# A gated block with routed experts: expert numbers kept in registers, expert transposes a pair ahead, a reordered first batch of rows, and the last down tile in two halves

**Profile.** How to read it: one execution, slowest core, us unless ns; L and a number is a source line. 1 busy time by engine, 2 the same in 40 slices (tenths; PEclk the granted TensorE clock), 3 DMA queues, 4 the chain that set the end, 5 groups by cost and what they waited for, 6 DMA issues and landing times.

```text
span 309.7 us, 4368 instructions
## 1 busy us (share of the span) xinstructions
PE 293.3 (95%) x1512; PEld 245.6 (79%) x1512; DVE 201.0 (65%) x443; ACT 138.1 (45%) x227; POOL 71.7 (23%) x73
## 2 busy tenths in 40 slices
PE   4899999999999999999997999699999999999994
PEld 4889878888788888888887777488788888888883
DVE  4764288899899997977777975432667524542531
ACT  1466564597595011776665444445832211211200
POOL 5519000178500202000004444200063222112000
PEclk9999999999999999999999999989999999999999
DMA  6939960000730362040008769822264424232200
GB/s 205 375 126 323 394 244 0 0 2 2 239 128 2 81 195 69 2 135 0 2 0 323 245 196 286 282 90 103 98 204 153 159 69 135 70 109 94 70 34 34
DMA packets 20618, 40.88 MB, mean 132 GB/s; under 512 B 3025, under 2 KB 5121, under 8 KB 20594
## 3 DMA queue, kind: packets, MB, share of 16 engines
q1 hardware_dynamic: 17458, 32.15, 30.3%
q0 software_dynamic: 3136, 8.43, 9.0%
HBM read 27.97 MB, written 12.61 MB: 131 GB/s over the span
## 4 chain that ended last, share of the span: by engine, by line
PE 71%; ACT 9%; DVE 9%; DMA 5%; SPq 4%; issue 3%; DVEq 0%; ACTq 0%
PE bank L1137 19%; PE bank L1139 19%; PE bank L1138 19%; ACT act_junk L543 7%; PE bank L1244 5%; PE bank L1291 3%; PE bank L1253 3%; DMA s<-w_gate_t 3%; SPq L312 2%; DMA slot_y<-y_sb 2%; DVE s L979 2%; DVE work L915 1%; DVE top L916 1%; PE bank L1236 1%; PE bank L1303 1%
## 5 line engine op out<-in xcount | busy, mean ns | idle before, releaser
L1137 PE MATMUL bank<-w_high,xnT_high 128*128 128x512 f32 (+2 forms) x192 | 71.8, 374 | 1.7 <-DVE xnT_low L724 1.0
L1139 PE MATMUL bank<-w_high,xnT_low 128*128 128x512 f32 (+2 forms) x192 | 71.5, 372 | 0.0
L1138 PE MATMUL bank<-w_low,xnT_high 128*128 128x512 f32 (+2 forms) x192 | 71.5, 372 | 0.0
L543 ACT ACTIVATE act_junk<-mag_rows,cur 128x1376 bf16<-128x1376 f32 x25 | 36.1, 1442 | 14.9 <-DVE cur L909 8.7
L1137 PEld LDWEIGHTS bank<-w_high,xnT_high 128*128 128x128 f32 x192 | 36.0, 188 | 8.2 <-DVE xnT_low L724 1.6
L1138 PEld LDWEIGHTS bank<-w_low,xnT_high 128*128 128x128 f32 x192 | 36.1, 188 | 5.7
L1139 PEld LDWEIGHTS bank<-w_high,xnT_low 128*128 128x128 f32 x192 | 36.0, 188 | 5.5
L1137 PE MATMUL bank<-w_high,sdT_high 128*128 128x512 f32 (+1 forms) x88 | 35.1, 399 | 0.0
L1139 PE MATMUL bank<-w_high,sdT_low 128*128 128x512 f32 (+1 forms) x88 | 34.7, 394 | 0.0
L1138 PE MATMUL bank<-w_low,sdT_high 128*128 128x512 f32 (+1 forms) x88 | 34.6, 393 | 0.0
L1113 DVE TENSOR_TENSOR y_sb<-mix_g,bank 128x512 f32<-128x512 f32 x8 | 5.5, 688 | 40.8 <-PE bank L1139 40.1
(11 more groups left out here) (208 smaller groups left out, 512.4 us busy)
## 6 DMA issues: line engine op xcount, KB each, us to landing
slot_y<-y_sb SPq DMA_DIRECT2D x1, 4096.0 KB, 16.7
slot_y<-y_sb SPq DMA_DIRECT2D x16, 256.0 KB, 2.6
s<-w_gate_t SPq DMA_DIRECT2D x2, 1024.0 KB, 12.2
xn_rows<-mag_rows SPq DMA_DIRECT2D x1, 2048.0 KB, 8.6
w_raw<-w_up_t SPq DMA_DIRECT2D x2, 1024.0 KB, 7.2
w<-expert_w SPq DMA_DIRECT2D x4, 512.0 KB, 3.9
w_more<-expert_w SPq DMA_DIRECT2D x4, 512.0 KB, 4.7
w_raw<-w_down_t SPq DMA_DIRECT2D x2, 1024.0 KB, 7.4
```

Source lines behind the costliest of these rows:

```text
L543: nc.scalar.activation(act_junk[:], mag[:, i, :], ACT.Sign, bias=cur[h][:, 0, i:i + 1], scale=-1.0, accum_out=signs[h][:, i:i + 1]).then_i ...
L1137: TE.matmul(dst, stat_high, mov_high, start=first, stop=False)
L1138: TE.matmul(dst, stat_high, mov_low, start=False, stop=False)
L1139: return TE.matmul(dst, stat_low, mov_high, start=False, stop=last)
```

**Starting point.**

| what | before |
|---|---|
| median of 3 runs | 311.65 us (310.71 to 312.40) |
| the profiled execution: its time, its span | 311.48 us, 309.7 us |
| TensorE matmul busy | 293.3 us, 95% |
| VectorE, ScalarE, GpSimd busy | 201.0, 138.1, 71.7 us |
| share of the chain that ended last, by engine | PE 71%, ACT 9%, DVE 9%, DMA 5%, SyncE's queue 4%, issue 3% |
| TensorE busy, 155 to 165 us, 165 to 175, 175 to 185, 185 to 195, 195 to 205, 205 to 215 | 8.33, 9.34, 9.34, 9.56, 6.92, 10.00 us |
| mean granted clock, 195 to 205 us (in the five others) | 0.83 (1.00) |
| DMA share in those six stretches | 0.16, 0.95, 0.60, 0.87, 0.67, 0.27 |

**Computes.**

```python
xn = layernorm(x)                                # x: 4 x 256 x 512, so 1024 rows
s = silu(xn @ w_gate.T)                          # I = 1376 columns
s[the 688 smallest |s| of each row] = 0          # K_FACTOR 0.5
s = (s * (xn @ w_up.T)) @ w_down.T
logits = xn @ router_w + router_b                # 16 experts, 4 groups
scores = softmax(logits) + router_bias           # best 2 groups, then best 2 experts
y = sum over experts e of gate[e] * ((silu(xn @ w1[e] + b1[e]) * (xn @ w2[e] + b2[e])) @ w3[e] + b3[e])
z = silu(xn @ sw1 + sb1) * (xn @ sw2 + sb2) @ sw3 + sb3
out = x + s * silu(y + z)
```

**Patch.** SyncE reads the 16 experts' numbers once into registers, ahead of the slots, and serves slot by slot: w3, store of y, then w1/w2. TensorE transposes the first pair before the last tile of the up product, and each later pair one pair ahead, between the h products, all unrolled and into two banks of its own; ScalarE's copies follow. VectorE's first slots stand elsewhere among the last steps of the search. In the first batch, ScalarE makes the first rows' high part after one weight piece in place of four, two of the four low pieces move from GpSimd to VectorE, and the first gate unit has a bank of its own. The last down tile is done as two halves of 256 columns, each finished and stored by itself. The warm-up has 12 matmuls in place of 14.

```diff
-    GATE_SPLITS = 1 + HC + NP_ - 1
+    GATE_HIGHS = 1 + HC + NP_ - 1
+    GATE_SPLITS = 1 + HC // 2 + NP_ - 1
...
-    BAD_BANK = 6
-    WARM = 14
+    BAD_BANKS = (6, 0)
+    XG_BANKS = (6, 7)
+    WARM = 12
...
+        gate_bank = lambda n: bank[(n - 1) % NP_ if n else 5]
         DOWN_BANKS, Z_BANKS = (3, 6), (7, 4)
+        LAST_BANKS = (6, 5)
...
+            def load_w12(e, slot):
+                sp.dma_start(w12_slots[slot], expert_w12[bass.ds(e * P, P), :]).then_inc(w12_loaded[slot], 16)
+
+            def load_w3(e, b):
+                sp.dma_start(w3[:, b, :], expert_w3[bass.ds(e * P, P), :]).then_inc(w3_loaded[b], 16)
+
+            def next_w12(e, slot, there):
+                with sp.If(e == there):
+                    sp.sem_inc(w12_loaded[slot], 16)
+                with sp.If(e != there):
+                    load_w12(e, slot)
+
+            def next_w3(e, b, there):
+                with sp.If(e == there):
+                    sp.sem_inc(w3_loaded[b], 16)
+                with sp.If(e != there):
+                    load_w3(e, b)
...
+            experts = [expert_of(j) for j in range(FULL)]
             for b in range(2):
-                load_w12(b, b)
+                load_w12(experts[b], b)
             for b in range(2):
-                load_w3(b, b)
+                load_w3(experts[b], b)
             sp.wait_ge(S["up_psum"], 4 * NP_)
             for b in range(2):
-                load_w12(2 + b, 2 + b)
+                load_w12(experts[2 + b], 2 + b)
...
-            for b in range(2):
-                sp.wait_ge(S["h_psum"], b + 1)
-                load_w12(b + 4, b, expert_of(b))
-            load_down_part(2)
-            load_down_part(3)
-            for p in range(1, FULL_PAIRS):
-                serve_pair(p, p % 2, None if p + 2 < FULL_PAIRS else n_extra > p + 2 - FULL_PAIRS)
+            for j in range(FULL):
+                if j >= 2:
+                    sp.wait_ge(S["y_psum"], j - 1)
+                    next_w3(experts[j], j % 2, experts[j - 2])
+                    sp.wait_ge(S["y_ready"], j - 1)
+                    store_y(j - 2, j % 2)
+                if j + 4 < FULL:
+                    sp.wait_ge(S["h_psum"], j + 1)
+                    next_w12(experts[j + 4], j % 4, experts[j])
+                else:
+                    with sp.If(n_extra > (j + 4 - FULL) // 2):
+                        sp.wait_ge(S["h_psum"], j + 1)
+                        next_w12(expert_of(j + 4), j % 4, experts[j])
+                if j == 1:
+                    load_down_part(2)
+                    load_down_part(3)
...
+            for half in range(2):
+                cols = slice(half * (BANK // 2), (half + 1) * (BANK // 2))
+                sp.wait_ge(S["o_ready"], NT + half)
+                sp.dma_start(out[(NT - 1) * P:NT * P, cols], o_sb[:, 1, cols]).then_inc(out_stored[1], 16)
             for b in range(2):
-                sp.wait_ge(out_stored[b], 16 * (NT // 2))
+                sp.wait_ge(out_stored[b], 16 * (NT // 2 + b))
...
-            for k in range(HC):
+            for k in range(HC // 2):
                 low_piece(wg_raw, LAST, k + 2, slice(k, k + 1))
+            pool.wait_ge(S["xn_ready"], NT)
...
             act.wait_ge(gate_w_loaded[LAST], 16)
-            for k in range(HC):
+            high_piece(wg_raw, LAST, slice(0, 1))
+            transposed_high(0)
+            for k in range(1, HC):
                 high_piece(wg_raw, LAST, slice(k, k + 1))
-            for t in range(HALF):
+            for t in range(1, HALF):
...
             def copy_xgT(j, b):
                 act.wait_ge(S["xgT_psum"], j + 1)
-                nc.scalar.activation(xgT[:, b, :], bank[b][:], ACT.Copy).then_inc(S["xgT_ready"], 1)
+                nc.scalar.activation(xgT[:, b, :], bank[XG_BANKS[b]][:], ACT.Copy).then_inc(S["xgT_ready"], 1)
+
+            for n in range(ROUNDS):
+                if n == ROUNDS - 1:
+                    for b in range(2):
+                        copy_xgT(b, b)
+                count_tiles(1, n)
...
+            for p in range(FULL_PAIRS):
+                for b in range(2):
+                    j = p * 2 + b
+                    if p >= 1:
+                        copy_y(j - 2, b, None if p == 1 else p * 16 - 16)
+                    silu_h(j, b)
+                    if p + 1 < FULL_PAIRS:
+                        copy_xgT(j + 2, b)
+                    if p >= 3:
+                        high_down(j - 6)
...
             normalise(0)
-            for t in range(HALF):
+            transposed_low(0)
+            a, b = PIECES[LAST]
+            for k in range(HC // 2, HC):
+                dve.wait_ge(S["w_high_ready"], k + 2)
+                V.tensor_tensor(proj(w_low)[:, k, a:b], wg_raw[:, k, a:b], proj(w_high)[:, k, a:b].bitcast(F32),
+                                ALU.subtract).then_inc(S["w_late_split"], 1)
+            for t in range(1, HALF):
...
-            def largest_counted(h, i):
+            def largest_counted(h, i, between=lambda: None):
 
                 step(V.scalar_tensor_tensor(work[:], mag[:, i, :], low[h][:, 0, i:i + 1], mag[:, i, :], ALU.is_le, ALU.mult))
+                between()
                 step(V.max(top8[:, i, :], work[:]))
...
-            for i in range(HALF):
-                largest_counted(1, i)
-                mul_h(i, i % 2)
+            largest_counted(1, 0)
+            mul_h(0, 0)
+            largest_counted(1, 1, lambda: mul_h(1, 1))
+            largest_counted(1, 2, lambda: mul_h(2, 0))
+            mul_h(3, 1)
+            largest_counted(1, 3)
+            mul_h(4, 0)
             exact_threshold(1)
-            mul_h(4, 0)
             check_cut(1)
...
+            def finish_last():
+
+                b = (NT - 1) % 2
+                dve.wait_ge(S["g_ready"], NT)
+                dve.wait_ge(out_stored[b], 16 * ((NT - 1) // 2))
+                dve.wait_ge(x_again[b], 16 * (NT // 2))
+                for half in range(2):
+                    cols = slice(half * (BANK // 2), (half + 1) * (BANK // 2))
+                    dve.wait_ge(S["down_psum"], NT + half)
+                    step(V.tensor_tensor(o_sb[:, b, cols], g[:, cols], bank[LAST_BANKS[half]][:, cols], ALU.mult))
+                    V.tensor_tensor(o_sb[:, b, cols], o_sb[:, b, cols], x_end[:, b, cols], ALU.add).then_inc(S["o_ready"], 1)
...
-                if n >= NP_:
+                    pe.wait_ge(S["w_split"], 1 + HC // 2 + c + 1)
+                if n > NP_:
                     pe.wait_ge(S["s_ready"], n - NP_ + 1)
                     if n <= NT:
                         pe.wait_ge(S["logits_ready"], n - NP_ + 1)
-                project(t, c, bank[n % NP_], by_chunk=(n == 0), router=(c == LAST)).then_inc(S["gate_psum"], 1)
+                project(t, c, gate_bank(n), by_chunk=(n == 0), router=(c == LAST)).then_inc(S["gate_psum"], 1)
...
+            def transpose_xg(b, slot, loaded):
+                pe.wait_ge(xg_loaded[slot], loaded)
+                for k in range(HC):
+                    ins = TE.transpose(bank[XG_BANKS[b]][:, k * P:(k + 1) * P], xg_slots[slot][:, k * P:(k + 1) * P],
+                                       ident[:])
+                ins.then_inc(S["xgT_psum"], 1)
 
             for t in range(NT):
+                if t == NT - 1:
+                    pe.wait_ge(S["s_masked"], 1)
+                    for b in range(2):
+                        transpose_xg(b, b, 16)
...
+            for p in range(FULL_PAIRS):
                 for b in range(2):
-                    transpose_xg(b, odd * 2 + b, round4 * 16 + 16)
-                for b in range(2):
-                    if not first:
-                        project_y(p * 2 - 2 + b, b, p * 16, None if second else p * 2 - 3 + b)
+                    j, loaded = p * 2 + b, (p // 2) * 16 + 16
+                    if p >= 1:
+                        project_y(j - 2, b, p * 16, j - 3 if p >= 2 else None)
                     elif b == 1:
                         pe.wait_ge(S["su_ready"], NT * NP_)
-                    project_h(p * 2 + b, b, odd * 2 + b, round4 * 16 + 16)
-
-            n_extra = extra(pe)
-            pe.wait_ge(S["su_ready"], (NT - 1) * NP_)
-            pair(0, 0, 0)
-            pair(1, 0, 1)
-            pair(2, 1, 0)
-            sum_bad(1)
-            pair(3, 1, 1)
-            with pe.Fori(2, FULL_PAIRS // 2) as r:
-                for odd in range(2):
-                    pair(r * 2 + odd, r, odd)
+                    project_h(j, b, j % 4, loaded)
+                    if p + 1 < FULL_PAIRS:
+                        transpose_xg(b, (j + 2) % 4, (p + 1) // 2 * 16 + 16)
+                if p == 2:
+                    sum_bad(1)
...
+                if t == NT - 1:
+                    for half in range(2):
+                        part = slice(half * (BANK // 2), (half + 1) * (BANK // 2))
+                        for k in range(IC):
+                            a, b = CHUNKS[k]
```

(99 more changed lines are left out.)

**Estimate beforehand.** The prediction took TensorE, busy 95% of the span, to bound the kernel. Its terms summed as 311.65 - 1.7 (start) - 6.8 (expert slots) - 0.6 (end) = 302.5 us, range 299.8 to 306.5.

**Outcome.** The kernel now needs 1.1% less time.

| kernel | median, lowest to highest | ratio to the kernel before, 95% interval |
|---|---|---|
| before | 311.57 us, 310.71 to 312.40 (4 runs) | |
| changed | 307.84 us, 307.47 to 308.17 (4 runs) | 0.9887 [0.9846, 0.9928] |

The change makes the kernel 3.7 us faster. The forecast was 9.2 us faster, and 307.84 us lies outside its range. A ratio leaves out runs over 1.5% longer than the fastest of the same kernel, in this document three of ten in "SyncE's reads back" and one of the kernel before.

The account below looks back on a forecast made before the run.

Parts of the forecast that it names:

- start -1.7: First batch of rows: first product 1.25 us earlier and a 0.60 us stop gone, about 1.7 us carried through.
- expert slots -6.8: Expert slots: of 6.5 us of TensorE's waits and 1.85 us of slow h, 6.8 us go.
- end -0.6: After the last matmul: the two closing additions, done in halves, cost half, about 0.6 us less.
- hT as a small remainder: Expert slots: of 1.3 us of waits for hT some stays, since the first slot's hT still waits for the search.
- a fall of the clock would vanish: Behind the 2.9 us wait for y's copy: one slot's h took 3.63 us, not 1.78; 1.85 us go.
- a stop of 0.60 us: Start, at 19.35 us: a stop that a bank of its own for the first unit takes away.
- paced by TensorE: From the start up to the second search: TensorE sets the pace, so about 1.7 us carry through.
- the forecast's way to slower: Stores of y stay behind weights, search 1.2 us later, halved matmuls' weight loads 4.7 us: 313.5 us; chance of slower 0.03.

Follow-up runs that it names:

- SyncE's reads back: The changed kernel with SyncE reading the experts' numbers anew, three reads a slot, new order kept: 309.39 us over 10 runs, ratio 0.9913.

**Why the prediction was wrong.**

It forecast 302.5 us from three terms: start -1.7, expert slots -6.8, end -0.6. Measured were 307.84 us. The kernel got faster by what SyncE does in the slots. The start gave nothing, and among the waits counted in the slots were some that VectorE sets and that no earlier work of TensorE removes; behind the one that was left the clock fell.

**What the 3.7 us come from: right.** The kernel before waited 2.9 us for a copy of y and then ran one slot's h at half clock, 3.63 us in place of 1.78. The copy had to wait for a store of y that was issued late and took 6.26 us to land. From its chain of waits (start us, us, what ran):

```profile
192.41 0.36 SPq L319
192.82 6.26 DMA slot_y<-y_sb
199.16 0.60 ACT y_sb L652
```

L319 issues the load of 512 KB that stands ahead of the store. The prediction laid the wait on SyncE, which needs about 4 us a slot with its reads of the experts' numbers and so falls behind TensorE. TensorE needs even less than the 3.5 us that it named: free of waits the changed kernel runs a slot in 3.08 us (h of one slot at 175.89 us, of the next at 178.97). SyncE's new part alone (numbers in registers, slot by slot, the store ahead of the 512 KB load), put into the kernel before, took 307.81 us, ratio 0.9878, against 307.84 us and 0.9887 with everything. That is the main cause of the measured gain. Order without registers took 309.83 us (0.9953), so the registers carry more than half of it. The prediction named only the reads; the store ahead of the 512 KB load counts as well. The rest of the change adds up to nothing by these two medians. Trace against trace with SyncE's part alone, it wins 1.08 us in the later slots and 0.73 at the end and loses 1.41 in the first slots and 0.90 ahead of them.

**First step that failed: the waits of the first slots counted as gain, with hT as a small remainder.** The prediction held that TensorE's waits for copies of transposed rows go because transposes run a pair ahead, and that little is left of the waits for hT. But up to the fifth slot's hT the slots are bound by VectorE, which still has the end of the second search to do: four times L938 and L940, 3.2 us each, and then the cut. In the kernel before, the first y of the slots started 46.48 us after VectorE had masked the first tile of s (after the first search), in the changed kernel 46.48 us after it as well. From that tile to the matmul that sums the bad rows, the end of the second search, the kernel before needed 60.01 us with the late transposes, and three variants with early ones, in which the clock held, 60.07, 60.11 and 60.17. In the changed kernel TensorE arrived sooner and waited 2.15 us in one piece, where before it had 1.67 and 0.67 us. Behind this one wait the clock fell to its lower level: y took 2.00 us and h 2.57, ScalarE's sil and VectorE's next hT came late, and the stretch grew to 61.47 us. Filling the wait with matmuls whose results nobody uses, nothing else, gave 306.19 us, 1.65 us back; moving the first hT ahead of the search's steps gave 305.76. So the slots brought 4.45 us by the traces (1.46 lost up to the sum of bad rows, 5.91 won behind it) and not 6.8. The forecast had counted that a fall of the clock would vanish; it vanished at 201 us and came up anew at 170.

The Trainium skill (TensorE: Matmul & The Clock Gate, "HAM oscillation — how this bites in real kernels") tells that waits between bursts of matmuls bring the clock down and that this is paid again behind each. The traces agree for 2.9 us of wait with an h of 3.63 us behind it, before, and for 2.15 us with an h of 2.57 after; behind waits of 1.99 and 1.74 us the clock held.

**Second step that failed: the start's gain carried to the end.** The prediction took 1.25 us from an earlier first product and the rest from a stop of 0.60 us, and let both run through "paced by TensorE". The stop went, with a bank of its own for the first unit. The first product came at 12.61 us in place of 13.03, 0.42 us earlier and not 1.25: with one piece of weights in front, ScalarE stood 2.03 us for the transposes of the first rows. The first product of the second batch of rows (tile 4) then came at 24.86 in place of 24.05, later, because VectorE and ScalarE, which work in order, set it and not TensorE. Rows of VectorE's timeline, before and changed (in brackets the idle time in front, and what ended it):

```profile
12.28 2.48 DVE L724 TENSOR_TENSOR xnT_low<-bank,xnT_high 128x512 fp32r<-128x512 f32 x4 [1.46 <-ACT xnT_high L558]
```

```profile
12.63 1.42 DVE L775 TENSOR_TENSOR w_low<-s,w_high 128x352 fp32r<-128x352 f32 x2
```

VectorE no longer stands 1.46 us for the first high part, but its two low pieces of weights take 1.42 us in the same place, ahead of its statistics of the second batch. Those came at 15.78 in place of 14.68 us, because x had landed 0.38 us later in this execution and the normalisation of rows took 2.56 us in place of 1.92. ScalarE's root came at 18.89 in place of 17.80, and behind the root stand a table load (1.28 us), a piece of weights (1.90 us) and only then the copy of tile 4 (23.45 in place of 22.68). TensorE stood 1.99 us there. Over seven traces tile 4's product is at 24.05, 24.70 and 24.86 with the new start and at 24.05, 24.34, 24.47 and 25.16 with the old one: no gain to be seen, and no sure loss either.

From there to the first masked tile every kernel with the new start needs 98.80 to 98.86 us, with the old one 98.45 or 98.46. These 0.4 us are a pause of VectorE ahead of its first masking, 1.18 us with the old start and 1.55 or 1.56 with the new one; why it is longer stays open. VectorE's timeline, before and changed:

```profile
120.94 4.78 DVE L979 SCALAR_TENSOR_TENSOR s<-mag_rows,cut,s 128x1376 f32<-128x1376 f32 x3 [1.18 <-issue]
```

```profile
122.13 3.21 DVE L1003 SCALAR_TENSOR_TENSOR s<-mag_rows,cut,s 128x1376 f32<-128x1376 f32 x2 [1.56 <-issue]
```

They come back in TensorE's wait for the first hT. With the old start that wait was 1.74 us, with the new one 2.15, and TensorE reached it 143.17 us after tile 4's product both times. TensorE's timeline, with the start undone and changed:

```profile
170.07 1.12 PE L1288 MATMUL bank<-w,hT 128*128 128x512 f32 x2 [1.74 <-DVE hT L1062]
```

```profile
170.18 2.00 PE L1301 MATMUL bank<-w,hT 128*128 128x512 f32 x2 [2.15 <-DVE hT L1073]
```

With the start undone, all else changed, the kernel took 305.52 us, 2.3 us less than the changed one. Of the 1.7 us between these two traces 1.40 are the stretch in which the clock fell or held, and only 0.09 lie before the masked tile. Two kernels with the new start in which the clock held, by the moved hT and by the filled wait, took 305.76 and 306.19 us, much the same. So the start is worth nothing here, and its harm went through how long TensorE then stood.

**The end: right.** Two halves of the last down tile were to save about 0.6 us of closing additions and cost TensorE nothing. From the transposes of s to the end it was 89.29 in place of 90.03 us, 0.74 less. 256-column matmuls start 0.12 us apart, 66 of them 7.9 us against 7.7 for 33 at 0.23. The weight loads stay hidden, so the 4.7 us that they were to cost in the forecast's way to slower did not occur.

The sum, by the traces: 2.9 us missed up to the first masked tile (+1.19 in place of -1.7), 2.35 in the slots, 0.14 won at the end, 5.1 us in all. Of the +1.19, 0.38 are the late x of this one execution.

**What to carry to other kernels.**

Before a wait of the bounding engine is counted as gain, look what the engine that ends it has been doing: if that one is busy without a break (here VectorE, 2.93 of 3.00 us), work brought forward only gathers the waits into one, and one long wait can cost the clock as well. Where such a wait can't be taken away, break it up or fill it, as 11 matmuls with unused results did for 1.65 us. Moving work to a free moment of an in-order engine delays everything behind it in that engine's queue: follow the queue to the next thing that TensorE needs. And an engine that only issues transfers has a pace too: keep numbers that it reads again and again in registers, and put the store that another engine waits for ahead of a large load.

**What the runs showed of the hardware that was not expected.**

- A wait of 2.15 us brought the granted clock to its lower level in the profile, and the mean clock was 0.987 or 0.994 in all four runs of the changed kernel. Waits of 1.99 us at 23 us (same trace), of 1.74 us (the kernel with the start undone) and of 1.66 us (the kernel with the first hT moved ahead) were followed by a clock of 1.00. The length of the wait alone may not decide it; that was not settled.
- VectorE's four normalisations of rows take 1.92 us alone, 2.56 with one low piece of GpSimd beside them (9.27 us, changed kernel) and 3.71 where GpSimd works all the time beside them (the kernel with the start undone, 8.76 to 12.72 us). The Trainium skill (SBUF — State Buffer, "Who interferes with whom") says that the two engines lock each other out of a shared pair of ports in such instructions; the traces agree.
- A slot took SyncE 4.0 to 4.3 us in the kernel before (stores of y issued at 184.57, 188.53 and 192.82 us). Its three reads of a number from SBUF are 1.8 to 2.0 us of that. Most rows of a read show 0.27 us and a second row of 0.15, but one in each slot 1.05, 0.87 and 0.81 us; why is open.
